# Attention with 16 heads: the weighted values in one run, the bias matmuls with 128 rows

### What is the reference?

```python
Q = relu(x @ Wq + bq); K = relu(ctx @ Wk + bk); V = relu(ctx @ Wv + bv)
# 16 heads of 16 features
scores = einsum('hbqd,hbkd->hbqk', Q_, K_) / 4
# keys whose row of K sums to zero, and keys behind the query, are masked
attn = softmax(scores)
out = relu(einsum('hbqk,hbkd->hbqd', attn, V_) @ Wo + bo)
out = x + out
return (out - out.mean(-1)) / (std(out, ddof=1) + 1e-8)
```

### What was edited?

`weighted_v` of all four chunks of a sequence is called in the first chunk of the next slot, after that chunk's scores, projection and transposition; before, three of the four calls lay in chunks 1 to 3 of the sequence's own slot. The matmuls that add a bias had three rows of operands, the three bfloat16 parts of the bias. They have 128 now, of which the other 125 are zero in `bias_parts`.

```diff
-        bias_parts = sb("bias_parts", [3, 2 * H], BF16)
+        bias_parts = sb("bias_parts", [P, 2 * H], BF16)
...
+            sp.wait_ge(pool_const, 1)
-            sp.dma_start(bias_parts[:], bias_parts1.rearrange("a m f -> a (m f)")).then_inc(bias_parts_in, 16)
+            sp.dma_start(bias_parts[0:3, :], bias_parts1.rearrange("a m f -> a (m f)")).then_inc(bias_parts_in, 16)
...
-                pe.matmul(dst, ones_bf[0:3, :], bias_parts[:, 0:H], start=True, stop=False)
+                pe.matmul(dst, ones_bf[:], bias_parts[:, 0:H], start=True, stop=False)
...
-                        pe.matmul(dst, ones_bf[0:3, :], bias_parts[:, H:2 * H], start=True, stop=False)
+                        pe.matmul(dst, ones_bf[:], bias_parts[:, H:2 * H], start=True, stop=False)
...
-                    b, cc = (n - LC, c - 1) if c >= 1 else (n - LC - 1, NC - 1)
-                    if s.has(b, NB):
-                        weighted_v(s, b, cc)
+                    b = n - LC - 1
+                    if c == 0 and s.has(b, NB):
+                        for cc in range(NC):
+                            weighted_v(s, b, cc)
...
+            pool.memset(bias_parts[:], 0.0)
```

### What does the profiler show before the change?

How to read it: one execution, slowest core, us unless ns; L and a number is a source line. 1 busy time by engine, 2 the same in 40 slices (tenths; PEclk the granted TensorE clock), 3 DMA queues, 4 the chain that set the end, 5 groups by cost and what they waited for, 6 DMA issues and landing times.

```text
span 1124.6 us, 34406 instructions
## 1 busy us (share of the span) xinstructions
PE 1039.8 (92%) x12162; PEld 732.5 (65%) x12162; DVE 778.9 (69%) x1709; ACT 668.5 (59%) x1061; POOL 593.2 (53%) x431
## 2 busy tenths in 40 slices
PE   3499999999999999999999999999999999999862
PEld 2366676667776767677666767767766766666532
DVE  3066677777777777777877777777777777787632
ACT  2246566666666656666666666666666666665531
POOL 4544556555565655555646555556565555554111
PEclk9789999999999999999999999999999999999975
DMA  6757667678676776787766767777767678766342
GB/s 133 198 158 192 174 176 199 183 211 227 193 201 194 188 194 193 209 217 200 201 187 186 202 197 210 215 198 207 198 183 202 186 209 216 199 173 175 87 93 79
DMA packets 150686, 209.34 MB, mean 186 GB/s; under 512 B 33838, under 2 KB 68717, under 8 KB 150638
## 3 DMA queue, kind: packets, MB, share of 16 engines
q1 hardware_dynamic: 150638, 208.69, 68.5%
HBM read 68.19 MB, written 17.83 MB: 76 GB/s over the span
## 4 chain that ended last, share of the span: by engine, by line
PE 73%; DVE 7%; issue 4%; SPq 2%; DMA 1%; ACT 1%; POOL 0%; DVEq 0%; POOLq 0%; ACTq 0%
PE qk_bank L442 13%; PE st_bank L492 12%; PE pv_bank L506 12%; PE misc_bank L549 10%; PE s_bank L478 8%; PE v_bank L457 8%; PE st_bank L495 2%; PE s_bank L481 2%; PE misc_bank L546 2%; DVE o_lo L785 2%; PE v_bank L454 2%; PE misc_bank L537 1%; DVE neg_max L731 1%; DVE shift_parts L738 1%; SPq L390 1%
## 5 line engine op out<-in xcount | busy, mean ns | idle before, releaser
L631 ACT ACTIVATE probs<-st_bank,key_bias 128x512 f32<-128x512 f32 x512 | 351.4, 686 | 296.4 <-PE st_bank L495 294.1
L731 DVE TENSOR_REDUCE neg_max<-s_bank 128x4 f32<-128x512 f32 x512 | 348.6, 684 | 150.8 <-PE s_bank L481 149.5
L875 POOL TENSOR_TENSOR rest<-proj,part 128x512 f32<-128x512 f32 x128 | 173.8, 1377 | 161.5 <-DVE part L702 159.6
L506 PE MATMUL pv_bank<-probs,v_aug 128*32 128x128 f32 x4096 | 220.6, 285 | 10.1 <-ACT o_raw L645 8.7
L492 PE MATMUL st_bank<-stack_q,stack_k 128*128 128x128 bf16 x2048 | 204.4, 223 | 5.3 <-DMA stack_q<-shift 5.3
L478 PE MATMUL s_bank<-stack_k,stack_q 128*128 128x128 bf16 x2048 | 199.4, 220 | 2.0 <-DMA stack_k<-part 2.0
L910 POOL TENSOR_TENSOR o_all<-o_all,recip_all 128x512 f32<-128x512 f32 x64 | 80.4, 1277 | 225.7 <-DMA recip_all<-recip_dram 225.7
L881 POOL TENSOR_TENSOR part<-rest,part 128x512 bf16<-128x512 f32 x128 | 153.0, 1216 | 86.7 <-DVE part L706 86.7
L492 PEld LDWEIGHTS st_bank<-stack_q,stack_k 128*128 128x128 bf16 x2048 | 116.3, 98 | 107.5 <-issue 98.7
L478 PEld LDWEIGHTS s_bank<-stack_k,stack_q 128*128 128x128 bf16 x2048 | 141.7, 98 | 3.8 <-issue 3.2
L506 PEld LDWEIGHTS pv_bank<-probs,v_aug 128*32 128x32 f32 x4096 | 82.7, 108 | 86.1 <-issue 36.4
(11 more groups left out here) (89 smaller groups left out, 1870.0 us busy)
## 6 DMA issues: line engine op xcount, KB each, us to landing
stack_q<-part SPq DMA_DIRECT2D x192, 256.0 KB
stack_k<-part SPq DMA_DIRECT2D x192, 256.0 KB, 4.1
xT_raw<-xT SPq DMA_DIRECT2D x32, 512.0 KB, 4.2
cT_raw<-cT SPq DMA_DIRECT2D x32, 512.0 KB, 4.2
x_rows<-x SPq DMA_DIRECT2D x32, 512.0 KB, 3.5
o_all<-o_raw SPq DMA_DIRECT2D x128, 128.0 KB, 4.0
recip_all<-recip_dram SPq DMA_DIRECT2D x128, 128.0 KB, 2.9
out<-z SPq DMA_DIRECT2D x32, 512.0 KB, 3.2
```

What stands on the lines that cost most here:

```text
L506: mm = pe.matmul(pv_bank[2 * D * j:2 * D * (j + 1), c * P:(c + 1) * P], v_aug[:, b % RING, CH * c + j, :], probs[:, c, j * P:(j + 1) * P], ...
L631: act.activation(probs[:, c, :], st_bank[c % 2][:], ACT.Exp, bias=key_bias[:, b % RING:b % RING + 1], scale=D ** -0.5).then_inc(exp_done, 1)
L731: dve.tensor_reduce(neg_max[:, b % 2, CH * c:CH * c + CH], s_bank[c % 2][:].rearrange("p (h k) -> p h k", k=P), AX.X, ALU.max, negate=True ...
L875: pool.tensor_tensor(rest[:, t, :], proj[tensor][:, t, :], parts[tensor][0][:, t, :], ALU.subtract).then_inc(rest_done, 1)
```

### How long did it take before?

| what | before |
|---|---|
| time, median of 3 runs (lowest to highest) | 1126.8 us (1126.01 to 1127.46) |
| profiled execution: its time / its span | 1126.29 us / 1124.6 us |
| TensorE matmul busy | 1039.8 us (92%) |
| TensorE weight loads busy | 732.5 us (65%) |
| VectorE busy | 778.9 us (69%) |
| ScalarE busy | 668.5 us (59%) |
| GpSimd busy | 593.2 us (53%) |
| DMA, share of 16 engines | 68.5% |
| granted TensorE clock, mean | 0.969 of full speed |

### What was expected?

TensorE, busy 92% of the span, was taken as the bound: 1.0 us saved per slot, 128 us over 128 sequences, gives 999 us; 38 us charged back gives 1035 us, 8 times in 10 between 990 and 1075.

### Did it help?

The edit saved 4.8% of the run time.

The kernel after took 1073.48 us (median of 4 runs, 1070.61 to 1076.79) against 1127.13 us before: a ratio of 0.9516, 95% interval 0.9491 to 0.9542, so about 54 us less. The profiled execution took 1074.03 us.

A forecast was written before the change was run, and what follows sets the result against it.

The forecast's parts named there:

- the path itself: TensorE's steady part, rows following each other without waits, one slot in about 7.9 us; the change was claimed to touch it.
- The saving on TensorE: Drains removed around weighted-values groups and bias matmuls: together 1.0 us per slot, 128 us over 128 sequences.
- The run: A sequence's weighted-values groups gathered on TensorE: three groups per slot save 0.23 us each, 0.7 us.
- The bias matmuls: Two three-row matmuls per slot on TensorE, with longer gaps than full-height neighbours: 0.3 us per slot saved.
- The charge of 0.3 us per slot: Part of the TensorE saving that comes back through later exponential, reciprocals and denser transfers: 38 us in all.
- the late exponential: A slot's first exponential waits for the weighted values, about 1.3 us later, and with it the copy feeding o_lo.
- the reciprocals: They reach GpSimd by transfers that do not shorten with the slots; GpSimd already sits idle 5.75 us for them.
- denser transfers: Transfers, at 68.5% of the engines' span, become denser; no size of its own.
- The way to a slower end: Held-back exponentials, o_lo and maxima stall TensorE over 1.0 us per slot, ending near 1150 us; chance of slower 0.04.

### Why was the prediction right in its direction and near its bound in size?

The kernel became 54 us faster because TensorE, which bounded it, no longer drains around the weighted values and the bias matmuls: a slot without waits fell from 7.88 us (the mean of slot 3 before; the four slots of a group are numbered 0 to 3) to 6.62 us (the shortest slot 3 after). That is worth 161 us over 128 slots, of which two of the four slots gave back 107: slot 0, which waits for VectorE, and slot 1, which ends with a transfer. The forecast was 1035 us, range 990 to 1075, with 0.93 for faster; the measured 1073.48 us lies just inside.

- **That the change acts on the path itself: right.** The kernel before had TensorE busy for 92% and few waits, and the slots that nothing else holds took over nearly the whole gain.
- **The saving on TensorE, forecast 1.0 us per slot: right in kind, too small.** It is 1.26 us in a slot without waits (7.88 - 6.62). The run was put at 0.7 us and gave 0.66 in an undisturbed slot when it was made alone (the kernel took 1113.51 us). The bias matmuls were put at 0.3 us and gave 0.57 when they were made alone (1085.38 us): the gap behind a three-row matmul closed from 0.21 to 0.03 us, not to the 0.12 us that was assumed. The forecast's own gaps come to 0.19 us for each of the two matmuls, 0.38 us and not 0.3.
- **The charge of 0.3 us per slot for what comes back: the step that failed.** 1.26 us in 128 slots are 161 us, 54 arrived, so 107 us came back, 0.84 us per slot. Slots 2 and 3 of each group of four kept 1.1 to 1.2 us; slots 0 and 1 became 0.29 and 0.49 us longer than before, so that they gave back 1.55 and 1.75 us of each group, some 50 and 56 us over 32 groups.
- **That the time lies inside the range: in part luck.** Two errors of opposite sign met: the saving was forecast 33 us too small (128 against 161) and the charge 69 us too small (38 against 107; the forecast's sum is 1037 us, its figure 1035). With the charge at its real size and the saving as forecast the sum would be 1106 us. The measured median is 1.5 us from the bound, and one of its four executions, at 1076.79 us, lies above it.
- **Where it was sought: half right.** The forecast named the late exponential, `o_lo` and the reciprocals, and denser transfers without saying which. TensorE's wait for `o_lo` grew by only 12 us, and with `o_hi` made ahead of that exponential the kernel took 1062.41 us, 11 us less than after. GpSimd's wait for the reciprocals hardly moved (5.75 and 5.50 us in the timelines before and after).
- **What was missed in slot 1: the transfer of the softmax shifts** (the negated row maxima, which the transposed scores of the next slot need). It is 8 KB, but it is issued behind six copies of 256 KB into the same stack, and takes 4.5 us there until TensorE can begin slot 2. Before, it was issued 3.08 us into the slot, and with the same 4.5 us, an estimate, 3.08 + 4.5 = 7.6 us fitted into 7.87; after, VectorE has the shift ready only 3.74 us into the slot, so the slot is 3.83 + 4.5 = 8.3 us long whatever TensorE saves. With three of those six copies cut to 16 KB the slot took 6.71 us and the kernel 1057.31; with the same cut in the copies behind the transfer it stayed at 8.36 us and 1074.35. Issued by ScalarE in a queue of its own it still took 4.6 us, and the kernel 1082.93. By the Trainium skill, DMA: Bandwidth & Descriptors, section Queues, rings and completion order, the queues of SyncE and ScalarE are rings on the same 16 engines, and a semaphore's increment lands only after every earlier write of its engine, from any queue. That the other queue did not help fits the first; the second is not where the time went: on its own queue the transfer's first packet began only 2.62 us after the issue (1.29 us in a group with no copies ahead), and the increment came 0.04 us behind the start of its last.
- **What was missed in slot 0: VectorE is held by GpSimd.** The small subtraction that ends `shift_parts` takes 0.17 us, but 1.08 to 1.20 us when it begins behind a large GpSimd instruction, and ends with that. It took over 1 us 28 times before as well (1.08 us in the timeline of before), and TensorE had the slack; after, it waits 28.3 us for it instead of 2.9. The run matters here: made alone it lengthened slot 0 by 0.91 us, while the bias matmuls alone shortened it by 0.30 us. That freeing VectorE of GpSimd would return this time was not tried.
- **The way to a slower end** (the run holds back what depends on it until TensorE stalls over 1.0 us per slot) came true only in slot 0, which the run alone made 0.91 us longer where it should have made it 0.66 shorter.

Why VectorE has the shift later in slot 1 (3.74 instead of 2.67 us) was not isolated. The timelines fit with its fixed work at the end of slot 0 reaching further into a shorter slot; the late `o_lo` is not the reason, since with it earlier the shift was still ready at 3.74 us.

### What carries over to other kernels?

Matmuls that use part of the array, few rows or a column strip, cost gaps on both sides here when they stood between full ones: gather them into one run, or fill the rows with zeros, and read the price from the distances between starts. Before you multiply such a saving by the number of slots, look for the slots that something else would end: per kind of slot, list the transfers and copies that the next slot waits for, with their time from issue to landing, and see which of them don't shrink. Here a small transfer was late by the bytes that were issued ahead of it, and another queue didn't change that.

### What did the runs show of the hardware that was not expected?

- The 8 KB transfer took 4.5 us from issue to use when copies of 1.5 MB had been issued ahead of it, and 4.6 us from another engine's queue; with 0.72 MB less ahead it was at most 2.9 us (6.71 - 3.83). From the other queue its first packet began 2.62 us after the issue, and 1.29 us after where no copies were ahead.
- A 16-column subtraction on VectorE took 1.08 to 1.20 us instead of 0.17 in 26 of its 128 executions after; each of the 26 began while GpSimd worked and ended within 0.04 us of the end of an instruction of GpSimd (521.52 and 521.49 us in the group that was looked at), while none of the 102 short ones lay inside such an instruction. The Trainium skill, SBUF — State Buffer, section SBUF: two separate sides, describes a port pair that the two engines lock for a whole instruction; the 26 fit it. But not every instruction of GpSimd held VectorE: with the 128-row bias alone 15 short executions, and with `o_hi` made first 20, lay wholly inside GpSimd's power of 4 elements per partition (about 1.0 us, `std` from `var_n`) and still took 0.17 us.
